# Expert combine weights spread by broadcast DMA through memory instead of selector products on the TensorE

**Profile.** One profiled execution on the slowest core, in us unless ns is written; L12 is line 12 of the kernel. 1 busy time (PEld: TensorE's weight loads), 2 busy tenths in 40 slices (PEclk: granted clock), 3 DMA queues, 4 the chain that ended last, 5 costly groups with the idle time before them and its releaser, 6 DMA issues. The chain is left out here.

```text
span 2278.1 us, 44178 instructions
## 1 busy us (share of the span) xinstructions
PE 1941.2 (85%) x13907; PEld 1356.6 (60%) x13907; DVE 1726.9 (76%) x3616; ACT 1225.8 (54%) x2385; POOL 661.4 (29%) x524
## 2 busy tenths in 40 slices
PE   3775999999959999999999988999989895565565
PEld 2443666666637777777777766666666663333343
DVE  5664888888857777877877855878888885788886
ACT  1442555555547667667667644565655553433442
POOL 0331000000014554554554541121121211344443
PEclk9997999999969999999999998999999997788887
DMA  6564222222200000000000000000000000010100
GB/s 213 158 178 130 80 76 78 77 74 78 70 1 1 1 1 0 0 0 0 0 0 0 1 1 0 0 0 0 0 0 0 0 0 14 33 41 32 41 37 23
DMA packets 113074, 82.00 MB, mean 36 GB/s; under 512 B 14248, under 2 KB 105632, under 8 KB 112384
## 3 DMA queue, kind: packets, MB, share of 16 engines
q1 hardware_dynamic: 109144, 75.09, 11.2%
q10 hardware_dynamic: 3880, 6.28, 0.8%
HBM read 49.83 MB, written 27.30 MB: 34 GB/s over the span
## 5 line engine op out<-in xcount | busy, mean ns | idle before, releaser
L1147 POOL TENSOR_TENSOR b_hidlow<-b_hid,b_hidhigh 128x512 fp32r<-128x512 f32 x272 | 351.3, 1292 | 334.2 <-ACT b_hidhigh L1190 334.2
L876 ACT ACTIVATE a_prob<-a_t 128x512 f32<-128x512 f32 x384 | 208.4, 595 | 171.7 <-PE a_t L757 171.7
L915 DVE TENSOR_REDUCE a_negmax<-a_s 128x4 f32<-128x1024 f32 (+1 forms) x192 | 234.5, 1223 | 44.7 <-PE a_s L731 42.6
L1210 ACT ACTIVATE b_act_g<-b_g 128x512 f32<-128x512 f32 x272 | 162.4, 597 | 166.9 <-PE b_c L1103 164.0
L1321 DVE TENSOR_TENSOR b_gu<-b_act_g,b_u 128x512 f32<-128x512 f32 x256 | 174.6, 682 | 90.4 <-ACT b_act_g L1210 90.3
L1190 ACT CAST b_hidhigh<-b_hid 128x512 fp32r<-128x512 f32 x272 | 167.7, 617 | 44.9 <-DVE b_hid L1330 43.9
L1330 DVE TENSOR_TENSOR b_hid<-b_gu,b_c 128x512 f32<-128x512 f32 x256 | 174.3, 681 | 4.2
L1114 PE MATMUL b_out<-b_hidhigh,b_wdhigh 128*128 128x512 f32 x272 | 154.2, 567 | 1.4 <-POOL b_hidlow L1147 1.4
L1679 POOL TENSOR_TENSOR c_adtu<-upto,c_adt 128x512 f32<-128x512 f32 x64 | 64.7, 1043 | 260.0 <-DVE c_adt L1758 260.0
L688 POOL COPY a_vst<-v 128x256 f32 (+1 forms) x32 | 12.9, 402 | 416.8 <-PE a_oT L782 416.8
L1514 PE MATMUL c_p<-wconv,c_hpad 128*128 128x256 f32 x512 | 122.5, 389 | 0.0
(11 more groups left out here) (338 smaller groups left out, 4938.6 us busy)
## 6 DMA issues: line engine op xcount, KB each, us to landing
parts_q<-a_partq SPq DMA_DIRECT2D x128, 128.0 KB, 2.3
a_qst<-parts_q SPq DMA_DIRECT2D x128, 128.0 KB
a_kst<-parts_k SPq DMA_DIRECT2D x256, 48.0 KB
parts_k<-a_partk SPq DMA_DIRECT2D x48, 128.0 KB, 2.4
a_kst<-parts_k SPq DMA_DIRECT2D x128, 32.0 KB
d_xg<-xT SPq DMA_DIRECT2D x16, 256.0 KB, 2.3
d_mod<-modrows SPq DMA_DIRECT2D x16, 256.0 KB, 3.3
out<-xT SPq DMA_DIRECT2D x16, 256.0 KB, 2.0
```

The source lines that it names most:

```text
L876: nc.scalar.activation(out, src, ACT.Exp, scale=float(HD) ** -0.5).then_inc(exp_done, 1)
L915: nc.vector.tensor_reduce(out, src, X, ALU.max, negate=True).then_inc(max_done, 1)
L1147: nc.gpsimd.tensor_tensor(hidp[1][:, slot, :], hid[:, (p + s) % 2, :], hidp[0][:, slot, :].bitcast(F32), ALU.subtract).then_inc(hlow_done, 1)
L1210: nc.scalar.activation(act_g[:, (p + s) % 2, :], ps_g[(p + s) % 2][:], ACT.Silu).then_inc(silu_done, 1)
```

**Timings so far.**

- median of 3 runs: 2278.39 us (2277.47 to 2279.73)
- the profiled execution's own time: 2280.38 us
- its span: 2278.1 us
- mean granted TensorE clock: 0.943
- PE busy: 1941.2 us (85%)
- DVE busy: 1726.9 us (76%)
- ACT busy: 1225.8 us (54%)
- POOL busy: 661.4 us (29%)

**Task.**

```python
def _L0_ffn_ref(x, gate_weight, e_score_correction_bias, experts_gate_up, experts_down, ...):
    # H = 128, I = 64, E = 32 experts, TOP_K = 6, N_GROUP = 8, TOPK_GROUP = 4, SCALE = 2.5
    scores = jax.nn.sigmoid(xf @ gate_weight.T)
    sfc = scores + e_score_correction_bias[None, :]
    ...                                   # best 4 of 8 groups, then the best 6 experts
    tw = jnp.take_along_axis(scores, topk_idx, axis=1)
    tw = tw / (tw.sum(-1, keepdims=True) + 1e-20) * SCALE
    combine = jnp.zeros((T, E)).at[jnp.arange(T)[:, None], topk_idx].add(tw)

    def expert_step(acc, inp):
        gu, dn, c = inp
        g = xf @ gu[:I].T
        u = xf @ gu[I:].T
        o = jax.nn.silu(g) * u @ dn.T
        return (acc + c[:, None] * o, None)
    routed, _ = jax.lax.scan(expert_step, zeros, (experts_gate_up, experts_down, combine.T))
    sh = jax.nn.silu(xf @ shared_gate_w.T) * (xf @ shared_up_w.T)
    return routed + sh @ shared_down_w.T
```

**Change tried.** The selector matrix, its products and the bf16 three-way split of the weights are gone. The weights of a group are transposed in fp32 (32 x 512), stored to a buffer in memory (`combine`), and read back by SyncE with a broadcast over 64 partitions for each expert, in four quarters of four pairs (eight experts); a quarter is two transfers of 512 KB. The SBUF tile `weight` holds two quarters, so a quarter is loaded once VectorE has finished the quarter that is two before it. `hid` now reads its second operand from SBUF. The routing steps of the next group are moved forward: shift from pair 4 to 2, routing product and selection from 5 to 3, transposition from 16 to 12; centring and variance move to pairs 14 and 15 of the group before.

```diff
--- before.py
+++ after.py
@@ -129,7 +129,6 @@
         for j in range(3):
             at = 64 * r + HALF // 2 * j
             LATE.append((k.selm[at:at + HALF // 2, :], d["c_selm"][0:HALF // 2, 0:HALF // 2 * P]))
-    k.sele = load("sele", [3 * NEXP, PAIRS * P], d["c_sele"], BF16, when=LATE)
     for n in ("wq", "wk", "wv", "wo"):
         k.w[n] = load(n, [P, P], d[n])
     k.bo = load("bo", [P, 1], d["bo"])
@@ -636,8 +635,8 @@
         ps_mT = [ps_s[pair_of(f, 2)][:, 0:T // 2].bitcast(BF16) for f in range(2)]
         stacks = [[sem(f"stacks{f}{s}") for s in range(2)] for f in range(2)]
         (s_ready, max_done, st_ready, exp_done, pv_done, mparts_ready, mT_ready, mT_done, v_done, oT_done, o_ready,
-         attn_ready, aT_ready, aT_done, wo_ready, wo_done, zeros, steps) = (sem(n) for n in (
-             "s max st exp pv mparts mT mTdone vdone oTdone o attn aT aTdone wo wodone zeros steps").split())
+         attn_ready, aT_ready, aT_done, wo_ready, wo_done, steps) = (sem(n) for n in (
+             "s max st exp pv mparts mT mTdone vdone oTdone o attn aT aTdone wo wodone steps").split())
         nload = 16 * 2 * (1 + len(TERMS))
         block = ctx.enter_context(nc.Block())
 
@@ -1003,7 +1002,9 @@
 
         hparts = [[sb(f"h{n}{s}", [P, GROUP], F32R) for n in ("high", "low")] for s in range(2)]
         wparts = [[sb(f"w{m}{n}", [P, (PAIRS + 1) * P], F32R) for n in ("high", "low")] for m in "gud"]
-        cT = [sb(f"cT{s}", [3 * NEXP, GROUP], BF16) for s in range(2)]
+        cT = sb("cT", [NEXP, GROUP])
+        QUARTER = PAIRS // 4
+        weight = sb("weight", [P, 2 * QUARTER, GROUP])
         act_g = sb("act_g", [P, 2, GROUP])
         gu = sb("gu", [P, 2, GROUP])
         hid = sb("hid", [P, 2, GROUP])
@@ -1017,16 +1018,16 @@
         top8, cnt, tot = sb("top8", [P, TILES, 8]), sb("cnt", [P, TILES]), sb("tot", [P, TILES])
 
         goes8, goes32 = grp("goes8"), full("goes32")
-        cparts = sb("cparts", [P, TILES, 3 * NEXP], BF16)
-        crest = full("crest")
         ps_ln, ps_out = pb("ln"), pb("out")
-        ps_g, ps_u, ps_c = ([pb(f"{n}{s}") for s in range(2)] for n in "guc")
+        ps_g, ps_u = ([pb(f"{n}{s}") for s in range(2)] for n in "gu")
         ps_route = ps_ln[:, 0:TILES * NEXP].rearrange("p (t e) -> p t e", e=NEXP)
-        ps_cT = ps_ln[0:3 * NEXP, 0:GROUP // 2].bitcast(BF16)
+        ps_cT = ps_ln[0:NEXP, :]
         ps_col = ps_ln[:, 0:TILES]
         ln = norm_parts(sem, sb, "ln")
-        h_ready, high_done, low_done, whigh_done, wsplit_done, logits, sig_done, cparts_ready, cT_ready, cT_done = (
-            sem(n) for n in ("h", "hhigh", "hlow", "whigh", "wsplit", "logits", "sig", "cparts", "cT", "cTdone"))
+        h_ready, high_done, low_done, whigh_done, wsplit_done, logits, sig_done, wts_ready, cT_ready, cT_done = (
+            sem(n) for n in ("h", "hhigh", "hlow", "whigh", "wsplit", "logits", "sig", "wts", "cT", "cTdone"))
+        stored, passed = sem("cstored"), sem("cpassed")
+        loaded = [sem(f"cloaded{c}") for c in range(2)]
         guc, silu_done, gu_done, rsteps, hid_done, hhigh_done, hlow_done, down_done, x_done, steps = (
             sem(n) for n in ("guc", "silu", "gu", "rsteps", "hid", "hidhigh", "hidlow", "down", "x", "steps"))
         NP = PAIRS + 1
@@ -1044,9 +1045,37 @@
                 with eng.Fori(0, G // 2 - 2) as i:
                     body(2 * i + 2, 0)
                     body(2 * i + 3, 1)
-            body(G - 2, 0)
-            body(G - 1, 1, last=True)
+            body(G - 2, 0, ahead=1)
+            body(G - 1, 1, ahead=0)
             finish(G - 1)
+
+        @block.sync
+        def _(sp):
+            def spread_weights(i, s):
+
+                sp.wait_ge(cT_done, i + 1)
+                sp.sem_inc(passed, 1)
+                sp.dma_start(k.combine[:, ds(i * GROUP, GROUP)], cT[:]).then_inc(stored, 16)
+                sp.wait_ge(stored, 16 * (i + 1))
+                sp.sem_inc(passed, 1)
+                for c in range(4):
+
+                    if c >= 2:
+                        sp.wait_ge(hid_done, NP * i + QUARTER * (c - 1) + 2)
+                    elif not isinstance(i, int) or i:
+                        sp.wait_ge(hid_done, NP * (i - 1) + QUARTER * (c + 3) + 2)
+                    sp.sem_inc(passed, 1)
+                    at = QUARTER * (c % 2)
+                    for r in range(2):
+                        rows = k.combine.rearrange("(q p r) t -> q r p t", q=4, r=2)[c, r, :, ds(i * GROUP, GROUP)]
+                        sp.dma_start(weight[EI * r:EI * (r + 1), at:at + QUARTER, :],
+                                     rows.partition_broadcast(EI)).then_inc(loaded[c % 2], 16)
+
+            spread_weights(0, 0)
+            spread_weights(1, 1)
+            with sp.Fori(1, G // 2) as i:
+                for s in range(2):
+                    spread_weights(2 * i + s, s)
 
         @block.tensor
         def _(pe):
@@ -1058,9 +1087,9 @@
                 last.then_inc(logits, 1)
 
             def turn(i, s):
-                pe.wait_ge(cparts_ready, i + 1)
+                pe.wait_ge(wts_ready, i + 1)
                 for t in range(TILES):
-                    last = nc.tensor.transpose(ps_cT[:, t * P:(t + 1) * P], cparts[:, t, :], k.identb[:])
+                    last = nc.tensor.transpose(ps_cT[:, t * P:(t + 1) * P], wts[:, t, :], k.ident[:])
                 last.then_inc(cT_ready, 1)
 
             def centre(i, s):
@@ -1077,6 +1106,8 @@
                 norm_centre_pe(nc, k, ln, k.xT[:, ds(i * GROUP, GROUP)], ps_ln[:])
                 for f in (var, spread, route, turn):
                     f(i, s)
+                for f in (centre, var):
+                    f(i + 1, 1 - s)
 
             def up(i, s, p, first):
 
@@ -1096,11 +1127,6 @@
                         pe.wait_ge(hid_done, NP * i + p + 1)
                     for j, (wp, hp) in enumerate(((whigh, low), (wlow, high), (whigh, high))):
                         last = nc.tensor.matmul(ps[(p + s) % 2][:], wp[:, w], hp[:], start=(j == 0), stop=(j == 2))
-                if p == 0:
-                    pe.wait_ge(cT_done, i + 1)
-                if p < PAIRS:
-                    pe.wait_ge(hid_done, NP * i + p + 1)
-                    last = nc.tensor.matmul(ps_c[(p + s) % 2][:], k.sele[:, w], cT[s][:], start=True, stop=True)
                 last.then_inc(guc, 1)
 
             def down(i, s, p):
@@ -1115,8 +1141,9 @@
                                             start=(p == 0 and j == 0), stop=(p == NP - 1 and j == 2))
                 last.then_inc(down_done, 1)
 
-            def body(i, s, first=False, last=False):
-                between = {} if last else {0: centre, 1: var, 3: spread, 5: route, 16: turn}
+            def body(i, s, first=False, ahead=2):
+                between = {} if not ahead else {0: spread, 3: route, 12: turn}
+                early = {} if ahead < 2 else {14: centre, 15: var}
                 for p in range(NP):
                     up(i, s, p, first)
                     if p >= LAG:
@@ -1125,6 +1152,8 @@
                         down(i - 1, 1 - s, NP + p - LAG)
                     if p in between:
                         between[p](i + 1, 1 - s)
+                    if p in early:
+                        early[p](i + 2, s)
 
             def finish(i):
                 for p in range(NP - LAG, NP):
@@ -1177,7 +1206,9 @@
 
             def turn(i, s):
                 act.wait_ge(cT_ready, i + 1)
-                nc.scalar.copy(cT[s][:], ps_cT).then_inc(cT_done, 1)
+                if not isinstance(i, int) or i:
+                    act.wait_ge(stored, 16 * i)
+                nc.scalar.copy(cT[:], ps_cT).then_inc(cT_done, 1)
 
             def high_h(i, s):
                 act.wait_ge(h_ready, i + 1)
@@ -1198,9 +1229,12 @@
                         scale_square(i, s)
                 for f in (deviation, shift, high_h, score_all, turn):
                     f(i, s)
-
-            def body(i, s, first=False, last=False):
-                between = {} if last else {0: (scale_square,), 1: (deviation,), 4: (shift, high_h), 5: (score_all,), 16: (turn,)}
+                for f in (scale_square, deviation):
+                    f(i + 1, 1 - s)
+
+            def body(i, s, first=False, ahead=2):
+                between = {} if not ahead else {2: (shift, high_h), 3: (score_all,), 12: (turn,)}
+                early = {} if ahead < 2 else {14: scale_square, 15: deviation}
                 for p in range(NP):
                     act.wait_ge(guc, NP * i + p + 1)
                     if p == 1:
@@ -1296,22 +1332,8 @@
                 rc.end(nc.vector.reciprocal(tot[:], tot[:]))
                 yield
                 rc.begin()
-                rc.end(nc.vector.scalar_tensor_tensor(wts[:], wts[:], ROUTE_SCALE,
-                                                      bc(tot[:].unsqueeze(2), [P, TILES, NEXP]), ALU.mult, ALU.mult))
-                yield
-
-                part = lambda j: cparts[:, :, j * NEXP:(j + 1) * NEXP]
```

(33 more changed lines are left out.)

**Outcome.** Slower: a run takes 1.5% more time than it did.

The changed kernel takes 2311.3 us (median of 4 runs, 2307.63 to 2314.56) against 2277.93 us: a ratio of 1.0146, with a 95% interval of 1.0128 to 1.0165. It is slower by 33 us where 37 us less was forecast. The span of the profiled execution grows from 2278.1 to 2310.1 us, and the stage of the experts accounts for it: from the first `gu` to the last `hid` it took 669.7 us before (685.14 to 1354.81) and 699.7 us after (687.64 to 1387.32), 30.0 us more, and it begins 2.5 us later. The clock granted to the TensorE over this stage was 1.00 before and 0.99 after, so the clock is not what made it longer.

The account below looks back on a forecast made before the run. TensorE was taken to set the pace in the stage of the experts. Saving 59 us less 8 (routing), 6 (load stalls) and 8 (first group) gave 37 us, or 2241 us, range 2220 to 2278.

Parts of the forecast that it names:

- the term for the second SBUF operand: `hid` reading two SBUF operands: 693 ns in the split of h against 682 with one in PSUM, so nothing of weight.
- The saving of 59 us: TensorE in the stage of the experts: one product of 0.23 us out of each of 256 pairs, all on the path.
- Routing moved forward: VectorE's idle time shrinks and three router operations press on a 2.06 us step: 0.5 us a group, 8 us back.
- The loads: Broadcast weight quarters of 1 MB land in 6 to 7 us, buffer free about 9.6 us; group-start stalls cost 6 us.
- The strongest way to end slower: Quarter loads take 11 us, each of 64 stalls about 1.5 us, 96 us in all, near 2330 us; slower 0.12.
- The first group: Start of the experts' stage: store and first load have nothing to hide behind, about 8 us.

**Why the prediction was wrong.**

**Main cause.** The change replaced the PSUM operand of `hid` by one in SBUF, so that `hid` reads two operands from SBUF, while GpSimd, at work in more than half of every step, reads two from there as well. Such a `hid` hardly gets on while GpSimd's operation runs; it ends 0.55 us after it. Of 256 such `hid`, 173 started inside a GpSimd operation, which added 116 us to VectorE's work: the mean `hid` went from 681 to 1134 ns. With `gu` written to PSUM and everything else of the change kept, `hid` took 671 to 693 ns and the kernel 2256.9 instead of 2311.3 us. With the loads cut to 2 KB each and the SBUF operand kept the kernel stayed at 2311.8 us. With the SBUF operand alone in the kernel before, that kernel rose from 2279.8 to 2347.7 us. So the operand's place costs 54 us in the changed kernel, more than enough to turn a gain into 33 us of loss. The Trainium skill states this in "SBUF — State Buffer", section "Who interferes with whom": a VectorE instruction with two SBUF inputs contends with a GpSimd instruction that reads SBUF, and the later one blocks. The traces agree, in the other order too: GpSimd's operation, 1.29 us alone, takes 1.74 us where `hid` came first, 0.1 us ahead of it (1121.25 and 1121.35 us).

**Why it lies on the path.** `hid` is rounded by ScalarE, then taken by GpSimd, and now the next `hid` must wait for that GpSimd operation. That closes a ring: 0.62 us of ScalarE, 1.29 us of GpSimd, 0.55 us to the end of the next `hid` and about 0.1 us between them, 2.57 us in the trace (ends of GpSimd's operation at 1101.63 and 1104.20 us). The TensorE needed 2.29 us for a step before, and about 2.05 us are seen in undisturbed steps without the product. Where the ring closes it is the longer of the two and sets the step, and the kernel gives up more than the product had cost. The starts of the TensorE's steps show where that is (means over the 14 groups between the first and the last): the steps of pairs 7 to 11 take 2.56 to 2.67 us, against 2.04 to 2.20 us with `gu` in PSUM, and the step of pair 12, with the transposition, takes 5.04 against 4.25 us. These six make 3.3 of the 3.4 us by which the two kernels differ in a group of 17 steps. They lie in the stretch where VectorE does the selection, whose operations stand between two `hid`: the next `hid`, or in two of these steps the `scalar_tensor_tensor` just ahead of it (1.20 us at 1105.63 us), then starts inside GpSimd's operation. In the last group, which has no routing beside it, the steps take 2.04 to 2.24 us: there every second `hid` starts 0.1 us ahead of GpSimd's operation, and it is GpSimd that waits.

**The step that failed** is the term for the second SBUF operand, which the prediction put at nothing. It read 693 ns on the split of h, an operation with two SBUF operands, and concluded that a second SBUF operand adds nothing "even beside GpSimd". The row does not bear that out: in the trace before, that split starts at 1035.54 us, and GpSimd's operation had ended at 1035.41 and the next began at 1036.59. It was timed in a gap, as were 14 of the other 15 splits. The same trace had the evidence. One split of h, the first, lies outside the stretch of that row and did start inside a GpSimd operation (665.65 to 668.82 us): it took 1518 ns and ended 0.55 us after it. And the `scalar_tensor_tensor` of the selection, 128x32, ran from 191 to 1117 ns:

```profile
L1234 DVE TENSOR_TENSOR b_hlow<-b_hT,b_hhigh x16: 691/693/1518, 667.9 to 1289.5; 128x512 fp32r<-128x512 f32 x16
...
L1263 DVE SCALAR_TENSOR_TENSOR b_geq<-b_gpre,b_geq x16: 191/1109/1117, 674.5 to 1298.5; 128x32 f32<-128x32 f32 x16
...
1001.89 1.29 POOL L1147 TENSOR_TENSOR b_hidlow<-b_hid,b_hidhigh 128x512 fp32r<-128x512 f32 x1 [0.59 <-ACT b_hidhigh L1190]
1002.12 1.11 DVE L1263 SCALAR_TENSOR_TENSOR b_geq<-b_gpre,b_geq 128x32 f32<-128x32 f32 x1
```

The small operation took 191 ns in the first group, with GpSimd idle, and 1109 ns at the median in the loop, where it starts inside GpSimd's operation and ends at 1003.23 us, 0.05 us after it. A sixfold range on one form with two SBUF inputs is the sign of a wait that the list of waits doesn't show, for it lies inside the instruction.

**The saving of 59 us** (256 products of 0.23 us) was right as a time of the TensorE: with `gu` in PSUM undisturbed steps follow each other at 2.04 to 2.05 us instead of 2.29. It was not right as a gain, for in that kernel, which has the routing moved as well, only 23 us arrived.

**Routing moved forward.** The prediction gave back 8 us for a VectorE that gets crowded by the router's operations in shorter steps. The new places cost 22 us when tried alone in the kernel before, with the transposition behind pair 13 (2301.4 against 2279.2 us). The TensorE has the transposition ahead of the next pair's products and stands before it until the selection is through, 23.1 us over 15 groups. The first step of the stage also starts 3.6 us later (684.94 against 681.36 us), as centring and variance of the second group now come ahead of it, and other steps give back some of this. With the product gone, `gu` in PSUM and the transposition behind pair 12 this wait was 22.5 us. It could not be moved away: one pair later it vanished and 34.0 us of waits for the loads came, with 2252.8 against 2256.9 us, which is no clear difference. The prediction had not weighed that the TensorE would meet the end of the selection.

**The loads** were sized too short, without harm: one transfer of 512 KB landed in 6.8 us at the median, and a quarter of 1 MB, from the issue of its first transfer to the landing of its second, took 8.6 us where 6 to 7 were estimated. That is still inside the 9.6 us that a buffer was to be free, and the waits for them came to 2.3 us in all against 6 forecast (in a slower stage, which leaves them more time). The strongest way to end slower had named the loads, and they were not the cause.

**The first group** was priced at 8 us; the first `hid` came 3.7 us later (689.55 against 685.87 us). With the loads cut to 2 KB it came at 688.12 us, so about 1.4 us of this are the load; the TensorE's first step of the stage started 2.7 us later (684.07 against 681.36 us).

**What stays open.** The sum of -59 us for the products and +22 us for the routing would be -37; the kernel with `gu` in PSUM shows -23. The other 14 us were not isolated by a run. The starts of the TensorE's steps place most of them: the steps of pairs 12 and 13 together take 6.06 us in the kernel before with its routing moved, and 6.41 us with `gu` in PSUM and no products, where 5.60 would be left without two products of 0.23 us. That is 0.8 us a group, 12 us over 15 groups. The TensorE waits for the selection directly before the transposition equally long in both, about 1.2 us. But with `gu` in PSUM its products of pair 12 take 2.65 us instead of 2.04: the first product for up waits 0.5 us for `gu` there, which is the 7.7 us in 15 waits of the list, in a step in which VectorE does the end of the selection. The four transpositions, in fp32, start 0.11 us apart where the four in bf16 start 0.06 us apart, 0.2 us a group more. So the places are seen in the traces; that a VectorE with less to do there would give the 14 us back was not tried.

**What to carry to other kernels.**

Before an operand of VectorE goes from PSUM to SBUF, look at what GpSimd does at that moment: a VectorE operation with both inputs in SBUF may stand until GpSimd's operation is over, and an intermediate result kept in a free PSUM bank avoids it. Read such a price from operations that start inside a GpSimd operation, or from the minimum and maximum of one form, never from a mean alone. When a step is made shorter, look also for the engine that will now reach a moved instruction before its input is there.

**What the runs showed of the hardware that was not expected.**

- A VectorE product of 128x512 with two SBUF inputs takes 677 ns alone and up to 1710 ns beside GpSimd; with one input in PSUM it takes 671 to 693 ns at any time, and writing `gu` to PSUM costs 691 ns against 681 to SBUF.
- An operation that is held ends later than the one that holds it by its own time alone less 0.13 to 0.15 us. VectorE's 128x32 `scalar_tensor_tensor`, 191 ns alone, ends 0.05 us after GpSimd's; its 128x512 product, 0.68 us alone, 0.55 us after it; GpSimd's, 1.29 us alone, 1.15 us after the `hid` that holds it.
- Broadcast loads that write 4 MB a group, 96 GB/s over the stage, leave the times of `hid` as they are (median 1242 ns with them and with them cut to 2 KB each), and the kernel's too (2311.3 and 2311.8 us).
